# Attention and a mixture of experts in one kernel: token rows stored in order and gathered by an inverted routing permutation, where they were scattered into expert order

### What does this kernel compute?

```python
x = x + tanh(g_xattn) * attention(layernorm(x), ctx)   # 4 kv heads of 16, 120 context rows per batch, rope on q and k
x = x + tanh(g_ffn) * moe(layernorm(x))

def moe(x):                                  # x as 2048 rows; 8 experts, hidden width 1024
    probs = softmax(x @ gate_w.T)
    w, idx = top_k(probs, 2)
    w = w / sum(w)
    combine = zeros.at[arange(T)[:, None], idx].add(w)
    for gup, dn, ce in experts:              # gup is 2048 x 256, dn is 256 x 1024, ce a column of combine
        g, u = split(x @ gup.T, 2)
        out += ce[:, None] * (silu(g) * u @ dn.T)
```

### What was edited?

The rows are stored once, in token order, by plain DMAs of SyncE, one for each set of batches. For each slot the number of its token is found by products on TensorE: GpSimd marks, for each pick, the place of its slot within a block (128 columns) and the blocks that begin at or below the slot (137 columns, times a value that holds the token), TensorE sums the products of the two marks, and VectorE subtracts neighbouring columns, which leaves a table of tokens by place and block. An empty slot gives a filler row. The blocks are gathered through that table by indirect DMAs of GpSimd, and the same table gives the addresses of the output. The order of the splits of the first weights and the second norm on GpSimd, and that of the ranks and a group of transposes on TensorE, are changed too.

```diff
-REGION = E * CAP
-META = E + 4
-XW = D + META
-RSTD, SHIFT, TOKEN = E, E + 1, E + 2
+SLOTS = E * CAP // P
+META = E
+XW = D + E + 2
+RSTD, SHIFT = E, E + 1
+INV_AT = D + E
+PICKS = 2 * TB
+DEPTH = 3
...
-    rows_d = nc.dram_tensor("rows_scratch", (REGION, XW), F32, kind="Internal").ap()
+    rows_d = nc.dram_tensor("rows_scratch", (T + P, XW), F32, kind="Internal").ap()
...
+            sp.dma_start(rows_d[T:T + P, :], x_d[T:T + P, :]).then_inc(rows_filler, 16)
...
+            rows_v = rows_d[0:T, :].rearrange("(t p) d -> p t d", p=P)
+
+            def store_rows(g):
+
+                a, z = TB * SETS[g][0], TB * (SETS[g][-1] + 1)
+                sp.wait_ge(row_ready, g + 1)
+                sp.wait_ge(rstd2_ready, z)
+                sp.dma_start(rows_v[:, a:z, :], x[:, a:z, :]).then_inc(rows_out, 16)
+
             for b in range(B):
+                if b - 2 in ENDS:
+                    store_rows(ENDS[b - 2])
                 sp.wait_ge(x2_ready, b + 1)
                 sp.dma_start(out_v[:, TB * b:TB * b + TB, :], x[:, TB * b:TB * b + TB, 0:D]).then_inc(out_init, 16)
                 if 3 <= b <= 5:
                     load_piece(b)
-
-            sp.wait_ge(ends_ready, 1)
-            for e in range(E // 2):
-                end = sp.value_load(ends_i[0:1, e:e + 1], min_val=0, max_val=REGION - P)
-                sp.dma_start(rows_d[bass.ds(end, P), :], x_d[T:T + P, :]).then_inc(fill_rest if e else fill_first, 16)
+            store_rows(NS - 2)
+            store_rows(NS - 1)
...
-            def send_rows(b):
+            def mark_places(b):
 
                 g = SET_OF[b]
                 pool.wait_ge(slot_ready, g + 1)
-                pool.wait_ge(row_ready, g + 1)
-                pool.wait_ge(rstd2_ready, 2 * (SETS[g][-1] + 1))
-                for t in range(TB * b, TB * b + TB):
-                    for k in range(2):
-                        nc.gpsimd.indirect_dma_start(
-                            out=rows_d, out_offset=bass.IndirectOffsetOnAxis(ap=slot[:, t, k:k + 1], axis=0),
-                            in_=x[:, t, :], in_offset=None).then_inc(scattered, 16)
+                if b >= DEPTH:
+                    pool.wait_ge(inverted, b - DEPTH + 1)
+                for i in range(PICKS):
+                    t, k = TB * b + i // 2, i % 2
+                    ins = nc.gpsimd.tensor_scalar(at_place[:, b % DEPTH, i, :], c("place"), place[:, t, k:k + 1], None,
+                                                  ALU.is_equal)
+                ins.then_inc(hits_ready, 1)
+
+            def mark_slots(b):
+                g = SET_OF[b]
+                pool.wait_ge(value_ready, g + 1)
+                for i in range(PICKS):
+                    t, k = TB * b + i // 2, i % 2
+                    ins = nc.gpsimd.tensor_scalar(upto[:, b % DEPTH, i, :], c("begin"), slot[:, t, k:k + 1],
+                                                  value[:, t, k:k + 1], ALU.is_le, ALU.mult)
+                ins.then_inc(upto_ready, 1)
 
             score_scale(0, 1)
             score_scale(1, 1)
             score_scale(2, 2)
+            pool.wait_ge(masks_in, 16)
             split_low_first(0)
             for t in range(1, B + 1):
                 if t in (2, 4):
                     score_scale(t + 2, 2)
+                for b in range(B):
+                    if SETS[SET_OF[b]][-1] + 2 == t:
+                        mark_places(b)
+                        mark_slots(b)
+                if t - 1 in ENDS:
+                    second_norm(ENDS[t - 1])
                 if t in (1, 2):
                     split_low_first(t)
                 if t == 2:
                     pool.wait_ge(w_lo_first, 3 * (PIECE // CHUNK))
                     pool.sem_inc(w_lo, 3)
-                for b in range(B):
-                    if SETS[SET_OF[b]][-1] + 2 == t:
-                        send_rows(b)
-                if t - 1 in ENDS:
-                    second_norm(ENDS[t - 1])
-            send_rows(B - 1)
-
-            def scatter(n, r):
+            mark_places(B - 1)
...
+            def column(s):
+                return pool.value_load(tab[0:1, 4, bass.ds(s, 1)], min_val=0, max_val=SLOTS - 1)
+
+            def keep_index(into, s, i):
+
+                nc.gpsimd.tensor_copy(into[:, i:i + 1], token_at[:, bass.ds(column(s), 1)]).then_inc(index_kept, 1)
+
+            def gather(s, q, index):
+
+                if not isinstance(s, int) or s >= 2:
+                    pool.wait_ge(x_staged, s - 1)
+                    pool.wait_ge(weights_kept, s - 1)
+                pool.sem_inc(index_settled, 1)
+                nc.gpsimd.indirect_dma_start(out=xg[:, q, :], out_offset=None, in_=rows_d,
+                                             in_offset=bass.IndirectOffsetOnAxis(ap=index, axis=0))                  .then_inc(x_loaded[q], 16)
+
+            def scatter(n, r, index):
 
                 pool.wait_ge(y_out, n + 1)
-                nc.gpsimd.tensor_copy(idx_s[:, :], meta[:, bass.ds((n & (KEEP - 1)) * META + TOKEN, 1)])\
-                  .then_inc(idx_s_ready, 1)
-                pool.wait_ge(idx_s_ready, n + 1)
                 pool.sem_inc(index_settled, 1)
                 nc.gpsimd.indirect_dma_start(
-                    out=out_d, out_offset=bass.IndirectOffsetOnAxis(ap=idx_s[:, :], axis=0),
+                    out=out_d, out_offset=bass.IndirectOffsetOnAxis(ap=index, axis=0),
                     in_=y[:, r, :], in_offset=None, compute_op=ALU.add).then_inc(y_added, 16)
...
             def step(s, r):
                 middle_piece(s)
-                scatter(s - 1, r)
+                pool.wait_ge(index_kept, s * 2 + 4)
+                here, ahead = (r + 1) % RING, (r + 2) % RING
+                scatter(s - 1, r, index_out[:, r:r + 1])
+                gather(s + 4, here % 2, index_in[:, here:here + 1])
+                keep_index(index_out, s, here)
+                keep_index(index_in, s + 5, ahead)
                 end_pieces(s)
                 pool.wait_ge(y_added, 16 * s)
                 pool.sem_inc(y_free, 1)
 
+            pool.wait_ge(token_at_ready, 1)
+            pool.wait_ge(rows_filler, 16)
+            pool.wait_ge(rows_out, 16 * NS)
+            gather(0, 0, token_at[:, 0:1])
+            pool.wait_ge(bases_ready, 1)
+            for s in range(1, RING):
+                keep_index(index_in, s, s)
+            keep_index(index_out, 0, 0)
+            pool.wait_ge(index_kept, 4)
+            for s in range(1, RING):
+                gather(s, s % 2, index_in[:, s:s + 1])
             pool.wait_ge(tables_ready, 1)
             end_pieces(0)
+            keep_index(index_in, RING, 0)
+            pool.wait_ge(index_kept, 5)
+            gather(RING, 0, index_in[:, 0:1])
+            keep_index(index_in, RING + 1, 1)
...
-            scatter(last, 0)
+            keep_index(index_out, last, RING)
+            pool.wait_ge(index_kept, last * 2 + 7)
+            scatter(last, 0, index_out[:, RING:RING + 1])
...
-                refill(s + 4, par)
                 end_pieces(s)
 
-            act.wait_ge(ends_ready, 1)
-            for e in range(E // 2, E):
-                end = act.value_load(ends_i[0:1, e:e + 1], min_val=0, max_val=REGION - P)
-                act.dma_start(rows_d[bass.ds(end, P), :], x_d[T:T + P, :]).then_inc(fill_rest, 16)
-            act.wait_ge(scattered, 16 * 2 * NT)
-            act.wait_ge(fill_first, 16)
-            act.dma_start(xg[:, 0, :], rows_d[0:P, :]).then_inc(x_loaded[0], 16)
-            act.wait_ge(bases_ready, 1)
-            act.wait_ge(fill_rest, 16 * (E - 1))
-            load_rows(1, 1)
             stage(0, 0)
-            refill(2, 0)
             x_high(0, 0)
             stage(1, 1)
...
+            def invert(b, first, last):
+
+                pe.wait_ge(hits_ready, b + 1)
+                pe.wait_ge(upto_ready, b + 1)
+                for i in range(PICKS):
+                    mm = nc.tensor.matmul(inv_ps, at_place[:, b % DEPTH, i, :], upto[:, b % DEPTH, i, :],
+                                          start=(b == first and i == 0), stop=(b == last and i == PICKS - 1))
+                mm.then_inc(inverted, 1)
...
                 if t + 1 < B:
                     scores(t + 1, 0)
+                if t < B:
+                    transpose_probs(t, 0)
                 if t - 2 in ENDS:
                     ranks(ENDS[t - 2])
-                if t < B:
-                    transpose_probs(t, 0)
                 if t + 1 < B:
                     scores(t + 1, 1)
...
+                if t - 3 in ENDS:
+                    pe.wait_ge(x2_ready, t - 1)
+                    group = SETS[ENDS[t - 3]]
+                    for b in group:
+                        invert(b, group[0], group[-1])
...
+            pe.wait_ge(x2_ready, B)
+            invert(B - 2, B - 2, B - 1)
             ranks(NS - 1)
+            invert(B - 1, B - 2, B - 1)
...
             def slots(g):
                 a, z = tiles_of(g)
                 n = z - a
```

(98 more changed lines are left out.)

### Where does the old version spend its time?

How to read it: one execution, slowest core, us unless ns; L and a number is a source line. 1 busy time by engine, 2 the same in 40 slices (tenths; PEclk the granted TensorE clock), 3 DMA queues, 4 the chain that set the end, 5 groups by cost and what they waited for, 6 DMA issues and landing times.

```text
span 471.8 us, 10704 instructions
## 1 busy us (share of the span) xinstructions
PE 430.7 (91%) x2477; PEld 352.2 (75%) x2478; DVE 207.2 (44%) x570; ACT 198.1 (42%) x388; POOL 221.8 (47%) x178
## 2 busy tenths in 40 slices
PE   7899897776599999999999999999999999999970
PEld 6556455443278888988888888888888888888860
DVE  2465637355614444444443344435443544443430
ACT  2467545311146333633643643364336435623310
POOL 3118673766208611961781592159215923932111
PEclk9999679765889999999999999999999999999985
DMA  8950034552503611371363163216321632111210
GB/s 272 397 189 25 22 115 143 193 197 99 156 25 112 203 23 34 112 212 23 70 204 84 23 212 112 34 23 212 112 34 23 212 112 34 23 35 25 34 27 13
DMA packets 22844, 49.66 MB, mean 105 GB/s; under 512 B 2908, under 2 KB 17188, under 8 KB 19620
## 3 DMA queue, kind: packets, MB, share of 16 engines
q1 hardware_dynamic: 9600, 33.33, 20.4%
q0 software_dynamic: 6432, 8.85, 10.0%
q10 hardware_dynamic: 6788, 7.21, 5.5%
HBM read 38.44 MB, written 12.17 MB: 107 GB/s over the span
## 4 chain that ended last, share of the span: by engine, by line
PE 77%; issue 5%; ACT 4%; DMA 4%; POOL 4%; DVE 3%; POOLq 0%; SPq 0%; ACTq 0%; DVEq 0%
PE sc L850 20%; PE att L870 20%; PE misc L850 10%; PE qbank L850 10%; PE pT L860 6%; DMA x<-in_x 2%; PE sc L711 2%; PE att L834 2%; POOL rows_scratch L391 1%; PE misc L727 1%; PE att L675 1%; PE misc L735 1%; PE qbank L700 1%; POOL dn L352 1%; ACT gu L502 1%
## 5 line engine op out<-in xcount | busy, mean ns | idle before, releaser
L870 PE MATMUL att<-dn,hT 128*128 x816 | 115.1, 291 | 0.4 <-DVE hT L1200 0.4
L870 PEld LDWEIGHTS att<-dn,hT 128*128 128x128 f32 x816 | 102.5, 192 | 0.9 <-issue 0.9
L850 PE MATMUL sc<-gu,xT 128*128 x408 | 102.2, 400 | 0.0
L850 PEld LDWEIGHTS sc<-gu,xT 128*128 128x128 f32 x408 | 74.2, 188 | 14.2
L850 PE MATMUL misc<-gu,xT 128*128 x204 | 81.4, 399 | 2.0 <-ACT xT L584 1.2
L850 PE MATMUL qbank<-gu,xT 128*128 x204 | 81.3, 398 | 0.0
L346 POOL TENSOR_TENSOR gu<-wraw,gu 128x2048 f32 x14 | 67.9, 5104 | 20.6 <-ACT gu L492 20.6
L417 POOL CAST idx_s<-xT_all 128x1 int32 x34 | 9.5, 280 | 137.0 <-DVE xT_all L1222 131.2
L421 POOL DMA_INDIRECT out<-xT_all,idx_s x34 | 53.3, 1569 | 27.9 <-POOL idx_s L417 27.9
L1196 DVE TENSOR_TENSOR xT_all<-xT_all,sc 128x512 f32<-128x512 f32 x34 | 23.4, 689 | 88.4 <-ACT xT_all L591 88.4
L1196 DVE TENSOR_TENSOR xT_all<-xT_all,qbank 128x512 f32<-128x512 f32 x34 | 23.4, 688 | 68.6 <-ACT xT_all L591 68.6
(11 more groups left out here) (141 smaller groups left out, 472.5 us busy)
## 6 DMA issues: line engine op xcount, KB each, us to landing
wraw<-in_gu SPq DMA_DIRECT2D x16, 1024.0 KB, 5.2
wraw<-in_dn SPq DMA_DIRECT2D x8, 1024.0 KB, 5.0
xT_all<-rows_scratch ACTq DMA_DIRECT2D x38, 134.0 KB, 2.1
x<-in_x SPq DMA_DIRECT2D x8, 268.0 KB, 11.1
xT_all<-in_xT SPq DMA_DIRECT2D x4, 512.0 KB, 11.1
out<-x SPq DMA_DIRECT2D x8, 256.0 KB
out<-xT_all,idx_s POOLq DMA_INDIRECT x34, 3.8
rows_scratch<-in_x SPq DMA_DIRECT2D x4, 134.0 KB
```

Of the source, the lines that this page charges most:

```text
L850: mm = nc.tensor.matmul(bank[2 * hf + n][:, :], xT[:, par, xp, k, :], gu_part(where, wp, k * 2 * I + col, HALF), start=(k == 0 and xp == 0 ...
L870: mm = nc.tensor.matmul(bank[6][:, 0:D], hT[:, hf, hp, j * P:(j + 1) * P], dn_part(where, wp, (hf * JH + j) * D, D), start=(hf == 0 and j ...
```

### How fast was the old version?

| What | us |
|---|---|
| time, median of 3 runs (lowest, highest) | 476.38 (473.64, 478.17) |
| time of the profiled execution / its span | 473.6 / 471.8 |
| TensorE busy, 130 to 449 us (319 us) | 318.2, granted clock 0.99 |
| TensorE busy, 74 to 92 us (18 us) | 14.05, granted clock 0.91 |
| TensorE busy, 92 to 104 us (12 us) | 9.00, granted clock 0.66 |
| TensorE busy, 104 to 114 us (10 us) | 5.75, granted clock 0.50 |
| GpSimd's 32 indirect stores of rows, L391 | 31.6 (0.988 each) |
| GpSimd subtract of 128x512, L352, four | 4.93 |
| GpSimd scalar operation on 128x4, L361, one | 0.22 |

### Did it help?

Run time went up by 2.0%.

| What | before | after |
|---|---|---|
| time, median of 10 runs each, us | 476.04 | 485.66 |
| ratio after to before, 95% interval | | 1.0197 (1.0167 to 1.0227) |
| span of the profiled execution, us | 471.8 | 483.4 |
| last ranks done (their last product starts), us | 113.43 | 125.01 |
| first product of the first block, us | 129.26 | 142.03 |

The kernel became 2% slower. All of it lies ahead of the first block (+12.8 us), and nearly all of that ahead of the last ranks (+11.6 us); the blocks themselves and the end took 1.1 us less. The traced execution of the kernel before was the fastest of its ten (473.6 us) and that of the kernel after lay near its median (485.3 us), so times read from the two traces differ by about 2 us more than the medians do.

What follows compares the result with a forecast made beforehand. From 130 us on TensorE was taken to bound the kernel (318.2 of 319 us busy). Before that, -5.1 - 4.2 + 8.5 + 0.7 - 0.6 = -0.7 us, perhaps 1 us more from a steadier clock: 474.7 us, range 469 to 480.5.

Steps and rivals of the forecast that it cites:

- The block stage is untouched by the gathers on GpSimd: From 130 us on: a block's gather sits behind an earlier block's store with over 9.4 us of lead, counted as zero.
- The 0.6 us forecast for the end: At the end of the kernel: the index is copied ahead, 0.6 us less.
- Sixteen marks of 0.45 us end before the second norm is due: GpSimd in the attention stage: marks finish before the norm, so ScalarE's waits of 3.75 and 1.33 us go, 5.1 us less.
- What follows from late marks: Late marks were counted as a 3.75 us norm wait left in place and some 3 us at the last inversion.
- the handover: Between last ranks and first block: the last inversion waits for marks some 3 us after the ranks; first block 0.7 us later.
- the largest term it had: TensorE before the attention output: 24 float32 products on the path, about 8.5 us added.
- The products cost about 8.5 us: TensorE between transposes and attention output: 24 float32 products of 137 columns, 0.28 to 0.53 us each, about 8.5 us added.
- The changes of order save 5.5 us (1.3 and 4.2): Attention stage: norm before split removes a 1.33 us wait; transposes inside the rank product's 1.90 us wait, five times, save 4.2 us.
- The strongest way to slower: Attention stage: all products at the low clock (12.7 us), marks at 0.9 us keep the 3.75 us wait; about 482 us.

### Why was the prediction wrong?

The forecast was 474.7 us, about the time before (476.0); the kernel took 485.7 us. The main cause of the loss: TensorE takes its products in the order of the program, and the products that invert the routing stand ahead of the attention output, while GpSimd needs 5.65 us to make the marks of one batch. TensorE stood four times at a product whose marks were not made, 12.9 us in all: 3.88 and 2.23 us ahead of an attention output, 3.45 us ahead of the last ranks and 3.36 us ahead of the last inversion. With GpSimd's marks left out it still waited 3.9 us for VectorE at the last two of these places, so about 9 us of the 12.9 are due to GpSimd. With the same marks on GpSimd and the same products, each product a turn of the loop later, the kernel took 470.97 us instead of 485.66. With the products left where they were and all but the last batch's marks made by VectorE, 2.0 us a batch, it took 471.75 us. The Trainium skill bears on it in "TensorE: Matmul & The Clock Gate", in the part "Architectural detail: the array is 16× 32×32, not 1× 128×128", which says that TensorE's queue can pull weight loads ahead of running products. The trace agrees as far as loads go: the attention output's weights began to load at 73.01 us, when the last product of the late marks had just begun. Its product, with its operand ready at 66.44 us, did not pass the waiting ones: it started only at 73.24 us, after them.

The steps of the prediction, one by one:

- *The block stage is untouched by the gathers on GpSimd.* Right: from the first block to the end 342.5 us before and 341.4 us after. The 0.6 us forecast for the end did not come: the last index is still copied right ahead of the last store, and from VectorE's last result to the end of the span it took 12.1 us before and 13.2 us after.
- *Sixteen marks of 0.45 us end before the second norm is due.* This step failed. The marks take 0.60 us (128 columns, one comparison) and 0.83 us (137 columns, comparison and product), so the eight of a batch cost 5.65 us where the four scatters cost about 5.1 (0.97 busy and 0.30 to the next, four times). ScalarE's wait for the second norm that was to vanish, 3.75 us, came back as 4.27 us; the other one, 1.33 us, did vanish. The estimate had been drawn between a tiny operation and a subtraction of whole tensors; no row had a comparison against a scalar of each partition. "GPSIMD Engine Reference" of the Trainium skill, section 4.1, "Engine selection", in the row that sends elementwise adding, multiplying and maximum to VectorE, says of GpSimd that "1-input is roughly line-rate". For these marks, comparisons with one tensor read, the measurement differs and decides: four of them take 2.36 and 3.3 us on GpSimd, and 0.86 and 1.12 us where VectorE makes them.
- *What follows from late marks.* This step failed too. The prediction had them only as a late norm and as some 3 us at the handover, the latter rightly (3.36 us; from the last ranks to the first block it took 15.8 us before and 17.0 us after, where 0.7 us more were forecast). That TensorE itself waits for marks ahead of the attention output and of the last ranks was no term of the sum: 9.6 us in three waits, of which some 8 us are due to the marks, about as much as the largest term it had. The two failures hang together: by an estimate from the trace, sixteen marks of 0.45 us, begun at 59.9 and 85.3 us as they were, would have ended at 67.1 and 92.5 us, just ahead of TensorE's coming to them at 67.4 and 94.4 us. The norm's wait, which the prediction had made the price of slow marks, was the smaller matter: with the products left out the marks still held the norm up for 3.13 and 4.06 us, and the kernel took 469.1 us.
- *The products cost about 8.5 us.* Right in duration: the 24 in the loop took 8.75 us (0.28 us each at the high clock, 0.55 us at the low one). What they add by themselves is less clear: with the marks left out, adding all 32 products took the kernel from 463.0 to 467.3 us, 4.3 us, and the start of the first block from 116.8 to 123.9 us, 7.1 us.
- *The changes of order save 5.5 us (1.3 and 4.2).* These put the second norm ahead of a split on GpSimd, and a group of transposes ahead of the ranks on TensorE. The sum is right in size: alone on the kernel before they took it from 476.3 to 470.8 us. Its terms are not shown by that, and one was misread: four turns of the loop, not five, have transposes to put into the ranks' wait, and the wait of 1.90 us that was to be filled belongs to the last turn, which has none and waited 2.16 us after the change. That the sum fits is in part luck.
- *The strongest way to slower* named marks of 0.9 us and gave 482 us, by the norm's wait that stays and products at the low clock. The direction and the culprit were there, TensorE's waits for the marks were not, and the time went past it.

Without marks and products the kernel took 463.0 us, 12.4 us under the kernel before on the same chip (475.4). The products cost 4.3 us of that by themselves and the marks 6.1, which together would have left a gain of about 2 us; the 12.3 us that came only with both, known to about 4 us, turned it into a loss.

### What carries over to other kernels?

When an engine that runs in order gets work with a new producer, cost not only the work but the moment at which its operand is ready against the moment at which the engine comes to it: here the same work a turn later was worth 14.7 us. A small elementwise operation is priced from a row of the same operation on the same engine, and where none is in the trace, the sum should be run at twice the guess as well, with every engine that waits for it in the sum: here marks at 0.9 us were tried and gave only 482 us, as TensorE's waits were missing. Two parts that cost little by themselves can cost much together, so a test that takes away one is read beside one that takes away the other, and both.

### What did the runs show of the hardware?

- GpSimd's comparison of 128 float32 columns with a scalar of each partition takes 0.60 us, and comparison with product on 137 columns 0.83 us; VectorE makes four of them in 0.86 and 1.12 us. GpSimd is 2.7 to 3 times slower, while it subtracts 512 columns of two tensors in 1.26 us.
- A product of 137 columns took 0.28 us at the high level of TensorE's clock (2.4 GHz) and 0.55 us at the low one (1.2 GHz). Between 71 and 92 us the granted clock was 0.69 in the changed kernel, a stretch that begins behind the wait of 3.88 us, and 0.94 in the one without GpSimd's marks; behind that wait TensorE was busy throughout from 73 to 82 us at a granted clock of 0.50, and the attention output and the products with the values of one batch took 5.03 us there, against 2.70 us at 85.3 us at a granted clock of 1.00. That the wait brought the low clock is not shown: with the products left out, and so without this wait, the granted clock between 71 and 92 us was 0.70 as well. What share of the 12.3 us is due to the clock was not separated from the waits.
